# Lora steps spread over rounds 2 to 7, two weight pieces turned by VectorE in 32x32 blocks

## What was changed

The plan names the lora steps one by one: transpose (`lora_t`), high and low part of the first factors (`lora_a`, `lora_a_lo`), high and low part of the second (`lora_b`, `lora_b_lo`). For the first batch they stood in rounds 7, 7 and 9, and now in 2, 3, 7, 5 and 7. The four lora sums of the first batch stand in rounds 12, 14, 16 and 18, not 11, 13, 15 and 16, and wo_0 is loaded and turned before wi_1. The second batch's W0 is loaded a second time, by 8 DMAs that put each 32x32 block where its transpose belongs; VectorE transposes the blocks in place in round 9 and adds the identity to the two diagonal blocks. The second batch's 64 expert rows are loaded alone, by 32 DMAs, and are turned in the same way in round 22. The eight and four TensorE transposes of these two pieces, and the second load of the shared fc2 rows, go.

```diff
 PHASES = [(2, 0), (2, 1), (3, 0), (2, 2), (3, 1), (2, 3), (3, 2), (3, 3)]
 CHUNKS = 8
 LAG = 2
-WI_WO_AT = (8, "wi_0"), (11, "wi_1"), (12, "wo_0"), (14, "wo_1")
+WI_WO_AT = (8, "wi_0"), (11, "wo_0"), (14, "wi_1"), (16, "wo_1")
 def make_plan():
...
     for at, piece in ((0, fc2_1), (1, fc1_1)):
         for name in ("w_plain", "w_hi", "w_lo"):
             put(at, name, piece)
+    for batch, at in ((0, (2, 3, 7, 5, 7)), (1, (27, 27, 28, 29, 30))):
+        for n, name in enumerate(("lora_t", "lora_a", "lora_a_lo", "lora_b", "lora_b_lo")):
+            put(at[n], name, batch)
     for at, name in ((1, "l1a"), (1, "h1"), (1, "h1_lo"), (2, "l0"), (2, "x1_copy"), (2, "l1b"), (2, "s"), (2, "stats"),
                      (3, "centre"), (4, "x2_tok"), (5, "ln_out"), (5, "x2_hi"), (6, "x2_lo"), (6, "x2")):
         put(at, name, 1)
     for at, piece in WI_WO_AT:
         put(at, "w_turn", (0, piece))
-    for batch, at in ((0, (7, 7, 9)), (1, (27, 28, 29))):
-        for n, name in enumerate(("lora_a", "lora_t", "lora_b")):
-            put(at[n], name, batch)
     for at, name in ((8, "b0"), (8, "bias"), (6, "w_diag"), (7, "w_adapt"), (10, "w_fold"), (10, "w_fold_lo"), (10, "b_fold")):
         put(at, name, 1)
-    for at, piece in ((11, "wi_0"), (13, "wo_0"), (15, "wi_1"), (16, "wo_1")):
+    for at, piece in ((12, "wi_0"), (14, "wo_0"), (16, "wi_1"), (18, "wo_1")):
         put_lora_sum(at, 0, piece)
+    for at, piece in ((9, "w0"), (22, "fc2_1")):
+        put(at, "blocks_turn", (1, piece))
     for at, piece in ((12, "w0"), (24, "fc2_1")):
-        put(at, "w_plain", (1, piece))
         put(at, "w_hi", (1, piece))
         put(at + 1, "w_lo", (1, piece))
     put_front(2, 14)
...
 PIECES = [arg for name, arg in PLAN if name in ("w_plain", "w_turn")]
 PIECE_NO = {arg: n for n, arg in enumerate(PIECES)}
-PLAIN = [arg for name, arg in PLAN if name == "w_plain"]
+PLAIN = [arg for name, arg in PLAN if name == "w_hi"]
+BLOCKS = [arg for name, arg in PLAN if name == "blocks_turn"]
 TURNED = [arg for name, arg in PLAN if name == "w_turn"]
 MERGED = [arg for name, arg in PLAN if name == "w_lora"]
 SLOT = {(0, piece): n % (RAW_SLOTS - 1)
         for n, piece in enumerate(("w0", "fc1_0", "fc1_1", "fc2_0", "fc2_1", "wi_0", "wi_1", "wo_0", "wo_1"))}
-SLOT |= {arg: RAW_SLOTS - 1 for arg in PIECES if arg[0]}
+SLOT[(1, "w0")] = RAW_SLOTS - 1
 SLOT_BEFORE = {arg: ([a for a in PIECES[:n] if SLOT[a] == SLOT[arg]] or [None])[-1] for n, arg in enumerate(PIECES)}
...
         plain_copied, pool_lo = sem("plain_copied"), sem("pool_lo")
         adapt_hi, adapt_lo = sem("adapt_hi"), sem("adapt_lo")
         turned = sem("turned")
+        blocks_loaded = [sem(f"blocks_loaded_{piece}") for _, piece in BLOCKS]
+        blocks_turned, blocks_diag = sem("blocks_turned"), sem("blocks_diag")
         summed = sem("summed")
         merged_hi, merged_lo = sem("merged_hi"), sem("merged_lo")
         la_hi, la_lo = sem("la_hi"), sem("la_lo")
...
             return flat.rearrange("p (j n) -> p j n", j=CHUNKS // 2)
         QUARTERS = P // BLOCK
+        w0_blocks, ex_blocks = (raw[:, SLOT[(1, "w0")], n * K * D:(n + 1) * K * D] for n in (1, 0))
+        BLOCK_LOADS = {"w0": 16 * K * QUARTERS, "fc2_1": 16 * CHUNKS * QUARTERS}
         def x_turned(t, k):
...
                     sp.wait_ge(pair_full, PAIR_NO[("w_plain", old)] + 1)
                 what, _, half = name.partition("_")
                 if name == "w0":
-                    sp.dma_start(slot[:, 0:K * D].rearrange("p (c h) -> p c h", c=K),
-                                 w0[bass.ds(subj[b], 1)].rearrange("a (c p) h -> p (a c) h", p=P)).then_inc(done, 16)
+                    load_w0(b)
                 elif what == "fc1":
                     source = fc1_w[int(half) * HALF:(int(half) + 1) * HALF, :]
                     sp.dma_start(slot.rearrange("p (c h) -> p c h", c=CHUNKS // 2),
...
                     for k in range(across):
                         for a in range(P // BLOCK):
                             sp.dma_start(parts[a * BLOCK:(a + 1) * BLOCK, k], source[k, a]).then_inc(done, 16)
+            def load_w0(b):
+                slot, done = raw[:, SLOT[(b, "w0")]], raw_loaded[SLOT[(b, "w0")]]
+                sp.dma_start(slot[:, 0:K * D].rearrange("p (c h) -> p c h", c=K),
+                             w0[bass.ds(subj[b], 1)].rearrange("a (c p) h -> p (a c) h", p=P)).then_inc(done, 16)
+            def load_w0_blocks(b):
+                source = w0[bass.ds(subj[b], 1)].rearrange("a (b r) (k a2 c) -> k a2 r (a b) c", r=BLOCK, k=K, c=BLOCK)
+                parts = w0_blocks.rearrange("p (k b c) -> p k b c", k=K, c=BLOCK)
+                for k in range(K):
+                    for a in range(QUARTERS):
+                        sp.dma_start(parts[a * BLOCK:(a + 1) * BLOCK, k], source[k, a]).then_inc(blocks_loaded[0], 16)
+            def load_expert_blocks(b):
+                sp.wait_ge(pair_full, PAIR_NO[("w_fold", b)] + 1)
+                source = ex_w[bass.ds(expert[b], 1)].rearrange("a (b r) (k a2 c) -> k a2 r (a b) c", r=BLOCK, k=CHUNKS, c=BLOCK)
+                parts = ex_blocks.rearrange("p (k b c) -> p k b c", k=CHUNKS, c=BLOCK)
+                for k in range(CHUNKS):
+                    for a in range(QUARTERS):
+                        sp.dma_start(parts[a * BLOCK:(a + 1) * BLOCK, k], source[k, a]).then_inc(blocks_loaded[1], 16)
             def load_lora(b):
                 if b:
...
             sp.wait_ge(adapt_hi, 2)
             sp.wait_ge(adapt_lo, 2)
             sp.wait_ge(rows_summed, 1)
-            load_piece(PIECE_NO[(1, "w0")])
+            load_w0(1)
             b0_loads(sp, subj[1], 1)
             w1_loads(sp, lang[1], 1)
             b1_load(sp, lang[1], 1)
...
             beta_loads(sp, lang[1], 1)
             shared_bias_loads(sp, rest_loaded[1], bias_raw[1], 0)
             expert_bias_load(sp, expert[1], 1)
-            for piece in ("wi_1", "wo_0", "wo_1"):
+            load_w0_blocks(1)
+            for piece in ("wo_0", "wi_1", "wo_1"):
                 load_piece(PIECE_NO[(0, piece)])
             for stage in PLAN:
                 name, arg = stage
                 if stage == ("w_lo", (1, "w0")):
-                    load_piece(PIECE_NO[(1, "fc2_1")])
+                    load_expert_blocks(1)
                 elif name == "ln_out" and arg + 2 < TILES:
                     load_x(arg + 2)
-                elif stage == ("lora_b", 0):
+                elif stage == ("lora_b_lo", 0):
                     load_lora(1)
                 elif name == "out":
                     rows = out_rows[arg * TOKENS:(arg + 1) * TOKENS, :]
...
                     fn(bias_of(arg, "b1_fold"), source[:, 0:1], ACT.Identity, bias=bias_of(arg, "b1")).then_inc(b1_folded, 1)
                 elif name == "w_hi":
                     b, piece = arg
+                    if arg in BLOCKS:
+                        if piece == "w0":
+                            act.wait_ge(blocks_diag, K)
+                            act.wait_ge(pair_full, PAIR_NO[("l0", b * PER_BATCH - 1)] + 1)
+                            dst, source = w0_hi[:], w0_blocks.rearrange("p (k n) -> p k n", k=K)
+                        else:
+                            act.wait_ge(blocks_turned, BLOCKS.index(arg) + 1)
+                            act.wait_ge(down_done, CHUNKS * (phase_of[(2, b * PER_BATCH - 1)] + 1))
+                            dst, source = fc2_hi[:, :, SHARED:D], ex_blocks.rearrange("p (j n) -> p j n", j=CHUNKS)
+                        fn(dst, source, ACT.Copy).then_inc(plain_hi, 1)
+                        continue
                     source = pair(("w_plain", arg))
                     act.wait_ge(pair_full, PAIR_NO[("w_plain", arg)] + 1)
                     if piece == "w0" and b:
...
                         dve.wait_ge(res_full, K * phase_of[(3, arg)] + k + 1)
                         v.transpose(out_tok[:].rearrange("p i d -> p (i d)")[:, k * TOKENS:(k + 1) * TOKENS],
                                     res[:, arg % RES_SLOTS, k]).then_inc(out_turned, 1)
+                elif name == "blocks_turn":
+                    b, piece = arg
+                    blocks = w0_blocks if piece == "w0" else ex_blocks
+                    dve.wait_ge(blocks_loaded[BLOCKS.index(arg)], BLOCK_LOADS[piece])
+                    v.transpose(blocks, blocks).then_inc(blocks_turned, 1)
+                    if piece == "w0":
+                        dve.wait_ge(blocks_turned, BLOCKS.index(arg) + 1)
+                        for k in range(K):
+                            on = blocks[:, k * (D + P):k * (D + P) + P]
+                            v.tensor_tensor(on, on, ident[:], ALU.add).then_inc(blocks_diag, 1)
+                elif name == "w_lo" and arg in BLOCKS:
+                    dve.wait_ge(plain_hi, BY_DVE.index(arg) + 1)
+                    if arg[1] == "w0":
+                        subtract_high(w0_lo[:], w0_blocks.rearrange("p (k n) -> p k n", k=K), w0_hi[:]).then_inc(plain_lo, 1)
```

(7 more changed lines are left out.)

## What the kernel has to compute

```python
x = x + (x @ W0[subj].T + b0[subj])
h = relu(x @ W1[lang] + b1[lang])
y = x + (h @ W2[lang] + b2[lang])
x = x + (layernorm(y) * gamma[lang] + beta[lang])
h = gelu(x @ fc1_w.T + fc1_b)                                # 1024 wide
x = x + concat(h @ fc2_w.T + fc2_b, h @ ex_w[exp].T + ex_b[exp])   # 192 + 64 columns
h = relu(x @ wi.T + 2 * x @ A_i.T @ B_i.T)                   # common and expert factors, ranks 16 + 16
x = x + (h @ wo.T + 2 * h @ A_o.T @ B_o.T)
```

## Where the time went without the edit

| | |
|---|---|
| median of 3 runs | 239.66 us (239.21 to 241.45) |
| the profiled execution's own time | 241.37 us |
| its span | 239.7 us |
| TensorE (PE) busy | 230.4 us, 96% |
| VectorE (DVE) busy | 135.1 us, 56% |
| ScalarE (ACT) busy | 112.0 us, 47% |
| GpSimd (POOL) busy | 35.0 us, 15% |
| granted TensorE clock, mean | 0.993 |

### Profiler output for the unedited kernel

One profiled execution on the slowest core, in us unless ns is written; L12 is line 12 of the kernel. 1 busy time (PEld: TensorE's weight loads), 2 busy tenths in 40 slices (PEclk: granted clock), 3 DMA queues, 4 the chain that ended last, 5 costly groups with the idle time before them and its releaser, 6 DMA issues.

```text
span 239.7 us, 3291 instructions
## 1 busy us (share of the span) xinstructions
PE 230.4 (96%) x1174; PEld 192.8 (80%) x1174; DVE 135.1 (56%) x220; ACT 112.0 (47%) x180; POOL 35.0 (15%) x30
## 2 busy tenths in 40 slices
PE   7599999999999999999999999999999999999994
PEld 6499888886868888888888888888888888788993
DVE  1419677747896855953747719942744482226222
ACT  2457883477555764135466542235455453222220
POOL 4121301104003443100000000100023422000000
PEclk9979999999999999999999999999999999999999
DMA  5797573644665550000050000000220000002202
GB/s 139 209 299 82 73 112 99 113 65 70 96 102 88 76 104 0 0 0 3 0 88 0 0 4 1 0 0 3 45 43 0 0 3 0 0 0 45 45 0 88
DMA packets 60465, 12.55 MB, mean 52 GB/s; under 512 B 55946, under 2 KB 59874, under 8 KB 60450
## 3 DMA queue, kind: packets, MB, share of 16 engines
q1 hardware_dynamic: 58722, 11.16, 25.6%
q10 hardware_dynamic: 1600, 1.18, 1.9%
q0 software_dynamic: 128, 0.01, 0.0%
HBM read 10.24 MB, written 2.10 MB: 51 GB/s over the span
## 4 chain that ended last, share of the span: by engine, by line
PE 89%; ACT 2%; DMA 2%; issue 2%; DVE 2%; SPq 1%; ACTq 0%
PE hid_ps L644 12%; PE hid_ps L646 12%; PE hid_ps L645 12%; PE acc L644 11%; PE acc L646 11%; PE acc L645 11%; PE pairs L649 3%; DMA b_raw<-in_L_cond_b_dram 2%; PE acc L845 2%; PE acc L846 2%; PE acc L844 2%; PE pairs L751 1%; PE pairs L752 1%; PE pairs L750 1%; PE pairs L653 1%
## 5 line engine op out<-in xcount | busy, mean ns | idle before, releaser
L1012 ACT ACTIVATE hid_hi<-hid_ps 128x512 fp32r<-128x512 f32 x32 | 19.1, 597 | 57.5 <-PE hid_ps L646 57.5
L1158 DVE SCALAR_TENSOR_TENSOR hid_lo<-hid_ps,hid_hi 128x512 fp32r<-128x512 f32 x32 | 22.0, 687 | 32.0 <-ACT hid_hi L1012 32.0
L1007 ACT ACTIVATE hid_hi<-hid_ps,bias 128x512 fp32r<-128x512 f32 x32 | 22.0, 687 | 34.1 <-PE hid_ps L646 33.8
L1033 DVE TENSOR_TENSOR hid_lo<-hid,hid_hi 128x512 fp32r<-128x512 f32 x32 | 22.2, 694 | 13.7 <-ACT hid L1010 13.6
L644 PE MATMUL acc<-hid_hi,fc_hi 128*128 128x512 f32 x64 | 25.8, 403 | 0.6 <-DVE hid_lo L1033 0.3
L644 PE MATMUL hid_ps<-res_hi,fc_hi 128*128 128x512 f32 x64 | 25.5, 399 | 0.0
L644 PE MATMUL hid_ps<-res_hi,wi_hi 128*128 128x512 f32 x64 | 25.4, 397 | 0.0
L646 PE MATMUL hid_ps<-res_hi,fc_lo 128*128 128x512 f32 x64 | 25.4, 396 | 0.0
L646 PE MATMUL hid_ps<-res_hi,wi_lo 128*128 128x512 f32 x64 | 25.4, 396 | 0.0
L646 PE MATMUL acc<-hid_hi,fc_lo 128*128 128x512 f32 x64 | 25.4, 396 | 0.0
L645 PE MATMUL hid_ps<-res_lo,fc_hi 128*128 128x512 f32 x64 | 25.3, 396 | 0.0
(11 more groups left out here) (156 smaller groups left out, 454.1 us busy)
## 6 DMA issues: line engine op xcount, KB each, us to landing
out_dram<-out_tok SPq DMA_DIRECT2D x24, 64.0 KB, 2.0
raw<-in_L_cond_fc_w_dram SPq DMA_DIRECT2D x2, 512.0 KB, 5.5
raw<-in_L_cond_wi_dram SPq DMA_DIRECT2D x16, 64.0 KB, 2.3
raw<-in_L_cond_wo_dram SPq DMA_DIRECT2D x32, 32.0 KB, 1.9
x_tok<-in_x_dram SPq DMA_DIRECT2D x16, 64.0 KB, 2.3
x_tok<-in_x_dram ACTq DMA_DIRECT2D x1, 512.0 KB, 3.6
raw<-in_L_cond_weight_dram SPq DMA_DIRECT2D x2, 256.0 KB, 2.8
raw<-in_L_cond_fc_w_dram ACTq DMA_DIRECT2D x1, 512.0 KB, 4.4
```

Source lines behind the costliest of these rows:

```text
L1007: fn(dst, hid_ps[:, arg % 2], ACT.Gelu, bias=bias_fc1(j)).then_inc(hid_hi_s, 1)
L1012: fn(dst, hid_ps[:, arg % 2], ACT.Relu).then_inc(hid_hi_s, 1)
L1033: return v.tensor_tensor(lo, whole, hi.bitcast(F32), ALU.subtract)
L1158: v.scalar_tensor_tensor(out=hid_lo[:, s], in0=hid_ps[:, arg % 2], scalar=0.0, in1=hid_hi[:, s].bitcast(F32), op0=ALU.max, op1=ALU.subtrac ...
```

## Timing with the edit

The edit saved 0.6% of the run time.

The changed kernel takes 238.05 us (median of 9 runs, 237.12 to 239.20) against 239.52 us before (9 runs, 239.07 to 241.45): a ratio of 0.994, 95% interval 0.9917 to 0.9963. It is faster by 1.5 us, 0.6%. The profiled execution took 237.73 us, with a span of 236.1 us. TensorE is busy for 227.5 us, VectorE for 137.3 us.

The account below looks back on a forecast made before the run. The prediction took the kernel to be bound by TensorE, busy for 96% of the span. It summed 239.7 - 1.6 (turns) - 1.0 (waits) + 0.1 (new wait) = 237.2, said 237.1 us, range 236.0 to 238.8.

Parts of the forecast that it names:

- turns: On TensorE: twelve fp32 128x128 turns taken off for the second batch's I + W0 and expert piece, worth 1.6 us.
- waits gained: TensorE's waits for the fold's low part (0.5 us), hid_lo and res (0.3 us each): 1.0 of 1.1 us gained.
- new waits: VectorE's transposes and identity adding in rounds 9 and 22, last lora sum in round 18: mostly hidden, 0.1 us left.
- the last lora sum: Falls in round 18, where VectorE is full; counted among the work mostly hidden, within the 0.1 us for a new wait.
- a late load of the expert blocks: At 0.59 us an issue, blocks land near 109 us, VectorE holds hid_lo, TensorE loses up to 3 us: about 240.1 us.
- The slack that the prediction counted on: In round 23 VectorE still had 2.13 us of slack before hid_lo, so most of its new work should be hidden.

## Afterwards

### Why the prediction of 237.1 us and a gain of 2.6 us was half right

The change gains 1.65 us by the two traces and 1.5 us by the medians (238.05 against 239.52 us, ratio 0.994). The time lay inside the range of 236.0 to 238.8 us; a gain of over 1% had been given 0.5 and a change within 1%, which came, 0.45. The sum had three terms: 1.6 us for turns (transposes of 128x128) taken off TensorE, 1.0 us for waits gained, and 0.1 us for new waits. They measured 1.3, 1.7 and 1.3 us. The last was wrong by a factor of more than ten, and that is why the gain came out smaller. That the time still lay within 1 us of the forecast is in part luck, as the waits gained came out 0.7 us larger than forecast.

**The main cause.** TensorE gained 1.69 us of waits, at the late lora steps and at the first lora sum, and 1.3 us of turns, and lost 1.3 us to new waits; that leaves, but for rounding, the 1.65 us. With the lora steps and sums, and the order of the wi and wo pieces that goes with them, moved and nothing else, the kernel took 238.43 us against 239.55, and TensorE had gained 1.69 us by round 19, with none of its turns removed. By the end 0.92 us of that were left, behind a new wait of 0.79 us. With only the transposes moved to VectorE, and the lora steps left in rounds 7 and 9, the kernel took 239.26 us, no measurable difference, and 0.12 us by the traces. The two parts need each other: 0.92 + 0.12 = 1.04 us apart, 1.65 us together. The block work in round 9 costs 1.14 us at TensorE's wait for `res` while the late lora step stands ahead of it, and nothing once that is gone: there VectorE itself waited 0.57 us for TensorE before `res`. Against that, together they lose 0.5 us at round 24, which neither loses alone, and 1.04 + 1.14 - 0.5 = 1.68.

**The turns: right in kind, a quarter too large.** The prediction priced the twelve turns taken off TensorE at 4.8 / 36 = 0.133 us each, 1.6 us in all. By the starts of the rounds the four of W0 were worth 0.42 to 0.45 us and the eight of the expert piece 0.81 to 0.86 us, so about 0.11 us each and 1.3 us in all.

**The waits gained: right places, too small.** The prediction said that TensorE's waits for the fold's low part, for `hid_lo` and for `res` would go, and counted 1.0 us of their reported idle times of 0.5, 0.3 and 0.3 us. By the starts of the rounds they were worth 1.69 us. A row's idle time begins at the modelled end of the matmul before; between two matmuls without a wait the starts are 0.23 us apart while each row says 0.40 us, so a wait costs more than its idle time: at `hid_lo` the starts were 58.54 and 59.24 us, 0.47 us more than 0.23 apart, for a row of 0.30 us. The next start came at 59.58 us, another 0.11 us late, and 0.57 us is what the round gained. The start of a matmul some way behind the wait is the safer measure.

**The new waits: the failed step.** The prediction left 0.1 us for the waits that VectorE's new work and SyncE's new loads would bring. They were 1.3 us, of two kinds.

- 0.79 us by round 22. The prediction saw that the last lora sum, put in round 18, falls on a full VectorE, and looked for the harm in VectorE's own queue. But its low part is a subtraction of 2.40 us on GpSimd, now from 95.15 to 97.55 us, and VectorE's addition to the variances of the third tile started at 95.72 and ended at 97.58 us: 1.86 us where it took 0.17 before. With that subtraction, and the rounding by ScalarE that feeds it, put one round later and nothing else moved, the addition took 0.17 us and the loss by round 22 was zero, with the sum still in its place; that kernel took 237.72 us. The Trainium skill, "SBUF — State Buffer", section "SBUF: two separate sides", says that VectorE and GpSimd share one port pair under an exclusive lock that is held for a whole instruction, and that VectorE needs it for operations with two SBUF inputs or in its two-port modes. The trace agrees: `hid_lo` with one of its inputs in PSUM ran in 0.68 us beside the same subtraction (98.22 us, in the run with it put later), while the step behind it, with two SBUF inputs, was held: 3.25 us for its four operations, which took 1.66 us without the subtraction. The addition has one SBUF input, so by that rule of the Trainium skill it must have run in a two-port mode. The traces do not show the mode, only that the addition ended with the subtraction.
- 0.5 us at round 24. The prediction named a late load of the expert blocks as the strongest way to a loss, but took it in its sum to be in time: 32 DMAs issued by SyncE, 0.49 us each, from 87.8 to 103.5 us, and VectorE wanting the blocks at about 104 us. Two things failed. First, 103.5 us is the end of the issues and not of the transfers. The issues came 0.51 us apart, from 88.49 to 104.67 us, and VectorE could go on only at 106.05 us, 1.38 us behind the last of them. Second, VectorE came for the blocks at 102.54 us and waited for 3.51 us. The 104 us had been read from the trace of before, where VectorE was free for them at 104.59 us. In the changed kernel TensorE stood 3.33 us ahead of that trace at round 22: 1.35 us by the change and 1.98 us because the profiled run of before had run late for another reason. VectorE, which had been held for 1.7 us on the way, was ahead by 2.05 us. SyncE's queue moved with neither: it issued the same DMA at 39.62 us in the trace of before and at 39.55 us in that of after. Loaded ahead of the lora factors, the same blocks cost nothing: 237.16 us. The slack that the prediction counted on was real, as 3.51 us of VectorE's idle time cost TensorE 0.5 us.

**What a gain by the profiles would have said.** The spans of the two profiled executions differ by 3.6 us. 1.98 us of that arose before round 8, ahead of all that was moved, where the profiled run of before had a granted clock of 0.66 between 10 and 15 us and took 241.37 us, against a median of 239.52. Compared from round 8 on, the traces and the medians agree.

### What to carry to other kernels

When a step is moved in a plan that all engines walk through in order, follow its parts on every engine: here the sum was harmless where it was put, and its low part on GpSimd held a small VectorE step beside it for ten times its length. When the change speeds up what comes ahead of a load's deadline, move the deadline by that gain, and count the load up to its landing and not to its last issue, before saying that it is in time. And book gains between two traces by the starts of matching matmuls, from behind the last difference that the change can't have made.

### What the runs showed of the hardware

- DMAs that SyncE issued one behind the other came 0.51 us apart for 8 KB in 64 runs of 128 bytes (the expert blocks), 0.49 us apart for 32 KB in 256 such runs (wo) and 0.54 us apart for 64 KB in 512 (x blocks, 8.60 us for 16 in the changed kernel; the 9.49 us of the kernel before hold one issue of 1.55 us): the price of an issue hardly depends on the size. Many small DMAs cost SyncE's queue by their number.
- VectorE's operations were told apart by where they read while GpSimd subtracted in SBUF: the statistics' aggregate (one SBUF input) ran in its usual 0.38 us at 95.31 us, the tensor_scalar of 128x4 behind it was held for some 1.7 us.
